# The ranks of the relation table move from a stage of their own into the first aggregation

## What was changed

The stage of the relation sort is gone. `aggregate` is replaced by `aggregate_and_rank`, which unrolls the aggregation over its 112 groups of four tiles and puts pieces of the relation sort behind groups: five counting masks behind each of groups 0 to 29, one base of 50 buckets behind each of groups 30 to 32, the two pieces of bucket numbers behind 34 and 35, two ranks behind each of groups 36 to 110, and the addresses at the end. Two products share a PSUM bank, since the counts and ranks take four banks. The scatters 328 to 415 of the first table run beside the GAT sort, behind 240 to 327.

```diff
@@ -478,88 +478,253 @@
         skip_runtime_bounds_check_because="a bucket is a count of starts below the tile")[1]
 
 
-def aggregate(nc, ph, cn, so, source, acc, weighted, transposed):
-
-
-    G, NG = 4, 4
+def aggregate_and_rank(nc, ph, cn, so, source, acc, s):
+
+
+    G, NG, H, R = 4, 4, 6, 4
     tiles, tab = so.tiles, so.tab
+    groups = tiles // G
     gath, hot = ph.sb("gath", [128, NG, G, D]), ph.sb("hot", [128, NG, G, P])
-    out_p = 128 if transposed else P
+    prod = [[ph.ps(f"prod{b}{i}", [128, 2, D]) for i in range(G // 2)] for b in range(2)]
...
+    s.load_columns(Phase(nc, ph.ctx, "co"))
+    c, nb, T, M = s.cols, s.nb, s.tiles, 50
+    NB = nb // M
...
+    key_h, hit = ph.sb("key_h", [128, c], F16), ph.sb("hit", [128, H, c], F16)
...
+    total = [ph.ps(f"total{g}", [128, 512]) for g in range(NB)]
+    small = ph.ps("small", [128, 512])
+    rank = total + [small]
...
+    COUNT, PLACE = 5, 2
+    first_base = nb // COUNT
+    first_number = first_base + NB + 1
+    first_rank = first_number + 2
+    last_rank = first_rank + nb // PLACE
...
+        @block.sync
+        def _(sp):
+            s.feed(sp)
+            s.clear(sp)
...
+            def one_hot(k, j):
+                t = k * G + j
...
+            def add_group(k):
+                numbers = tile_numbers(nc, "vector", so.tb, k * G, G)
+                dve.wait_ge(used[k % NG], k // NG + 1)
                 for j in range(G):
-                    one_hot(0, g, j)
-            with dve.Fori(0, rounds - 1) as r:
-                one_round(r, False)
-            one_round(rounds - 1, True)
+                    a = acc[:, bass.ds(numbers[j], 1), :].rearrange("p a f -> p (a f)")
+                    nc.vector.tensor_tensor(a, a, prod[k % 2][j // 2][0:P, j % 2, :], ALU.add).then_inc(summed, 1)
+                    if k + 2 < groups:
+                        one_hot(k + 2, j)
+                    dve.wait_ge(summed, k * G + j + 1)
+                dve.sem_inc(added[k % 2], 1)
+
+            def hit_of(n):
+
+                if n >= H:
+                    dve.wait_ge(hit_used, n - H + 1)
+                if n >= nb + H:
+                    dve.wait_ge(copied, n - nb - H + 1)
+                nc.vector.tensor_scalar(hit[:, n % H, :], key_h[:, :], float(n % nb), None, ALU.is_equal).then_inc(hit_made, 1)
+
+            def keys():
+
...
+                for h in range(2):
+                    nc.vector.tensor_copy(tri_2[:, h, :], cn["tri"][0:64, 0:64])
+                nc.vector.tensor_scalar(unit[0:64, :], cn["ident"][0:64, 0:M], 256.0, None, ALU.mult)
+                nc.vector.tensor_copy(unit[64:128, :], cn["ident"][64:128, 64:64 + M]).then_inc(formed, 1)
...
+                chain(nc.vector.memset(s.tab[:, :, :], 0))
+                nc.vector.memset(s.tab[:, :, 1].bitcast(F32), -1.0).then_inc(s.empty_ready, 1)
+                nc.vector.memset(pos[:, :], 0.0)
+                dve.wait_ge(s.loaded, 16 * s.n_loads)
+                chain(nc.vector.tensor_copy(key[:, :], s.col["key"][:, :]))
...
+                chain(nc.vector.tensor_copy(key_h[:, :], key[:, :]))
+                chain(nc.vector.tensor_copy(pos2[:, :], s.col["other"][:, :]))
+                chain(nc.vector.scalar_tensor_tensor(run[:, :], run[:, :], float(N), pos2[:, :], ALU.mult, ALU.add))
+                chain(nc.vector.tensor_copy(s.rec[:, :, 0], run[:, :]))
+                nc.vector.tensor_copy(recf[:, :, 1], loc[:, :])
+                chain(nc.vector.memset(pos2[:, :], 0.0))
+
+            def lots_of(g):
+
+                dve.wait_ge(hit_used, (g + 1) * M)
+                chain(nc.vector.tensor_tensor_scan(incl[:, :], ones_c[:, :], total[g][:, 0:c], 0.0, ALU.mult, ALU.add))
+                chain(nc.vector.tensor_scalar(lots[:, g:g + 1], incl[:, c - 1:c], 1.0 / 128, -127.0 / 256, ALU.mult, ALU.add))
+                whole(lots[:, g:g + 1])
+                chain(nc.vector.tensor_scalar(lots[:, g:g + 1], lots[:, g:g + 1], 1.0, None, ALU.add))
+                dve.sem_inc(lotted, 1)
+                chain(nc.vector.tensor_tensor(excl[:, :], incl[:, :], total[g][:, 0:c], ALU.subtract))
+
+            def bases_of(g):
+
+                dve.wait_ge(started, g + 1)
+                chain(nc.vector.tensor_copy(start[:, g:g + 1], small[:, g:g + 1]))
+                nc.vector.tensor_scalar(begun[:, g, :], cn["ramp"][0:M, 0:T], start[0:M, g:g + 1], None, ALU.is_ge)
+                chain(nc.vector.scalar_tensor_tensor(excl[:, :], start[:, g:g + 1].to_broadcast([128, c]), 128.0, excl[:, :],
+                                                     ALU.mult, ALU.add))
+                chain(nc.vector.tensor_scalar(high[:, :], excl[:, :], 1.0 / 256, -255.0 / 512, ALU.mult, ALU.add))
+                whole(high[:, :])
+                nc.vector.tensor_copy(bases[0:64, g, :], high[0:64, :])
+                chain(nc.vector.scalar_tensor_tensor(bases[64:128, g, :], high[64:128, :], -256.0, excl[64:128, :], ALU.mult, ALU.add))
+                dve.sem_inc(based, 1)
+
+            def number(i):
+                m = min(512, T - 512 * i)
+                dve.wait_ge(numbered, i + 1)
+                chain(nc.vector.tensor_scalar(s.tb[0:1, 512 * i:512 * i + m], small[0:1, 0:m], -1.0, None, ALU.add))
+                dve.sem_inc(based, 1)
+
+            def place(n):
+                dve.wait_ge(ranked, n + 1)
+                if n >= 2:
+                    dve.wait_ge(copied, n - 1)
+                nc.vector.copy_predicated((pos, pos2)[n % 2][:, :], hit[:, (nb + n) % H, :].bitcast(I16), rank[n % R][:, 0:c]).then_inc(copied, 1)
+
+            def addresses():
+                dve.wait_ge(copied, nb)
+                chain(nc.vector.tensor_tensor(pos[:, :], pos[:, :], pos2[:, :], ALU.add))
...
+                chain(nc.vector.tensor_copy(s.addr[:, :], run[:, :]))
+                dve.sem_inc(s.recs_ready, 1)
+
+            for k in range(2):
+                for j in range(G):
+                    one_hot(k, j)
+            keys()
+            for k in range(groups):
+                if first_rank + 1 < k <= last_rank + 1:
+                    for n in range((k - first_rank - 2) * PLACE, (k - first_rank - 1) * PLACE):
+                        place(n)
+                add_group(k)
+                if k < first_base:
+                    for n in range(k * COUNT, (k + 1) * COUNT):
+                        hit_of(n)
+                if first_base <= k < first_base + NB:
+                    lots_of(k - first_base)
+                if first_rank <= k < last_rank:
+                    for n in range((k - first_rank) * PLACE, (k - first_rank + 1) * PLACE):
+                        hit_of(nb + n)
+                if first_base <= k < first_base + NB:
+                    bases_of(k - first_base)
+                if first_number <= k < first_number + 2:
+                    number(k - first_number)
+            for n in range(nb - PLACE, nb):
+                place(n)
+            addresses()
 
         @block.tensor
         def _(pe):
...
+            def sums(k):
+                g = k % NG
+                pe.wait_ge(gathered[g], 16 * G * (k // NG + 1))
+                pe.wait_ge(hot_ready[g], k // NG + 1)
+                if k >= 2:
+                    pe.wait_ge(added[k % 2], k // 2)
+                for j in range(G):
+                    ins = nc.tensor.matmul(prod[k % 2][j // 2][0:P, j % 2, :], hot[:, g, j, :], gath[:, g, j, :], start=True, stop=True)
+                ins.then_inc(used[g], 1)
+
+            def count(n):
+                g, b = n // M, n % M
+                pe.wait_ge(hit_made, n + 1)
+                nc.tensor.matmul(total[g][:, 0:c], one_cols[:, M - 1 - b:M + 127 - b], hit[:, n % H, :],
+                                 start=(b == 0), stop=(b == M - 1)).then_inc(hit_used, 1)
+
+            def first_tile(g):
+                pe.wait_ge(lotted, g + 1)
...
+            def ranks(n):
+                g, b, to = n // M, n % M, rank[n % R][:, 0:c]
+                pe.wait_ge(hit_made, nb + n + 1)
+                if n >= R:
+                    pe.wait_ge(copied, n - R + 1)
+                nc.tensor.matmul(to, tri_h[:, :], hit[:, (nb + n) % H, :], start=True, stop=False).then_inc(hit_used, 1)
+                nc.tensor.matmul(to, unit[:, b:b + 1].to_broadcast([128, 128]), bases[:, g, :], start=False, stop=True).then_inc(ranked, 1)
+            for k in range(groups):
+                sums(k)
+                if k == 0:
+                    pe.wait_ge(formed, 1)
+                if 1 <= k <= first_base:
+                    for n in range((k - 1) * COUNT, k * COUNT):
+                        count(n)
+                if first_base <= k < first_base + NB:
+                    first_tile(k - first_base)
+                if first_number <= k < first_number + 2:
+                    numbers(k - first_number)
+                if k == first_rank:
+                    pe.wait_ge(based, NB + 2)
+                if first_rank < k <= last_rank:
```

(114 more changed lines are left out.)

## The program it belongs to

```python
def _L0_gnn_ref(x, weight, bias, rows, cols, vals):
    support = jnp.matmul(x, weight)
    msgs = vals[:, None] * support[cols]
    out = jax.ops.segment_sum(msgs, rows, num_segments=x.shape[0])
    return out + bias
...
def _L1_gnn_ref(x, edge_index, edge_types, ...):
    transformed = jnp.einsum('ni,rio->rno', x, W) + b[:, None, :]
    src, dst = (edge_index[0], edge_index[1])
    msgs = transformed[edge_types, src]
    agg = jnp.zeros((N_REL, num_nodes, D_OUT), x.dtype).at[edge_types, dst].add(msgs)
...
x = x + _L0_gnn_ref(xn, ...) + _L0_mix_ref(xn[None], ...)[0]
x = x + _L0_ffn_ref(_layernorm(x), ..., L0_ffn_edge_index)[0]      # a GAT gate, then experts
x = x + _L1_gnn_ref(xn, edge_index, edge_type_6, ...) + _L1_mix_ref(xn[None], ...)[0]
x = x + _L1_ffn_ref(_layernorm(x)[None], ...)[0]
```

## Baseline

| | before |
|---|---|
| median of three runs | 5378.46 us (5377.13 to 5383.42) |
| the profiled execution's time | 5377.93 us |
| its span | 5376.1 us |
| PE / DVE / ACT / POOL busy share of the span | 72% / 46% / 17% / 40% |
| granted TensorE clock, mean | 0.768 |
| aggregation: gathers of the first table | 448, from 845.3 to 1404.9 us |

### Profiler output for the unedited kernel

One profiled execution on the slowest core, in us unless ns is written; L12 is line 12 of the kernel. 1 busy time (PEld: TensorE's weight loads), 2 busy tenths in 40 slices (PEclk: granted clock), 3 DMA queues, 4 the chain that ended last, 5 costly groups with the idle time before them and its releaser, 6 DMA issues. The chain is left out here.

```text
span 5376.1 us, 75610 instructions
## 1 busy us (share of the span) xinstructions
PE 3847.5 (72%) x19144; PEld 2852.5 (53%) x19145; DVE 2487.8 (46%) x7462; ACT 918.5 (17%) x2168; POOL 2137.0 (40%) x2227
## 2 busy tenths in 40 slices
PE   2765475565449999649989567777678999739595
PEld 0552222343323329648975256666666767539485
DVE  4378796555426664552234355655652333230101
ACT  0200000000011112003431011111113333206242
POOL 2666245777567646536100146666650000000202
PEclk7977687777555555559999777777768999869797
DMA  1100002333300020000003233333691000050112
GB/s 48 25 2 4 10 2 80 105 105 105 50 8 13 11 8 1 1 14 22 0 28 102 88 93 95 92 96 92 90 83 18 5 6 5 22 169 0 37 31 67
DMA packets 185061, 246.31 MB, mean 46 GB/s; under 512 B 74917, under 2 KB 146497, under 8 KB 184087
## 3 DMA queue, kind: packets, MB, share of 16 engines
q0 software_dynamic: 91392, 146.81, 13.9%
q1 hardware_dynamic: 93591, 98.68, 6.0%
HBM read 192.10 MB, written 53.17 MB: 46 GB/s over the span
## 5 line engine op out<-in xcount | busy, mean ns | idle before, releaser
L1523 POOL DMA_INDIRECT r_gath<-transformed,tab_c x576 | 548.3, 952 | 407.4 <-PE r_prod L1664 252.5
L1664 PE MATMUL r_prod<-r_hot,r_gath 128*128 128x125 f32 x2304 | 413.9, 343 | 194.6 <-DVE r_hot L1576 144.3
L222 POOL DMA_INDIRECT table_ka<-ka_rec,ka_addr x416 | 405.7, 975 | 341.6 <-issue 125.0
L222 POOL DMA_INDIRECT table_wc<-wc_rec,wc_addr x416 | 406.8, 978 | 334.2 <-issue 125.6
L561 PE MATMUL ag_prod<-ag_gath,ag_hot 128*125 128x256 f32 x896 | 331.7, 534 | 259.0 <-DMA ag_gath<-support,ka_tab 259.0
L506 POOL DMA_INDIRECT ag_gath<-support,ka_tab x448 | 424.4, 947 | 231.0 <-issue 136.2
L1664 PEld LDWEIGHTS r_prod<-r_hot,r_gath 128*128 128x128 f32 x2304 | 379.8, 252 | 227.9 <-DVEq L1591 123.7
L561 PEld LDWEIGHTS ag_prod<-ag_gath,ag_hot 128*125 128x125 f32 x896 | 223.3, 261 | 367.0 <-issue 175.9
L2237 POOL DMA_INDIRECT by_expert<-f_nodes,f_pos x25 | 29.5, 1180 | 954.1 <-DVE f_pos L2212 946.8
L1585 DVE TENSOR_TENSOR r_sT<-r_sT,r_prod 128x250 f32 x576 | 239.5, 416 | 360.2 <-PE r_prod L1664 166.5
L948 POOL DMA_INDIRECT bm_gath<-gat_rows,kb_tab x288 | 271.6, 943 | 128.6 <-issue 73.8
(11 more groups left out here) (551 smaller groups left out, 7437.0 us busy)
## 6 DMA issues: line engine op xcount, KB each, us to landing
transformed<-c_tr SPq DMA_DIRECT2D x75, 250.0 KB
r_gath<-transformed,tab_c POOLq DMA_INDIRECT x576, 2.8
f_wd<-in_L_ffn_Wd_dram SPq DMA_DIRECT2D x8, 1024.0 KB
ag_gath<-support,ka_tab POOLq DMA_INDIRECT x448, 2.7
table_ka<-ka_rec,ka_addr POOLq DMA_INDIRECT x416, 2.1
table_wc<-wc_rec,wc_addr POOLq DMA_INDIRECT x416, 2.1
bm_gath<-gat_rows,kb_tab POOLq DMA_INDIRECT x288, 2.4
e_w<-in_L_ffn_W_dram SPq DMA_DIRECT2D x8, 512.0 KB
```

The costliest lines, as they stand in the source:

```text
L222: nc.gpsimd.indirect_dma_start(self.table, bass.IndirectOffsetOnAxis(ap=self.addr[:, c:c + 1], axis=0), self.rec[:, c, :], None).then_inc( ...
L1523: nc.gpsimd.indirect_dma_start(gath[:, b, t % G, :], None, source, bass.IndirectOffsetOnAxis(ap=tab[:, t, 0:1], axis=0)).then_inc(gathered ...
L1664: ins = nc.tensor.matmul(prod[g % 2][:, j, h * P:(h + 1) * P], gath[:, b, j, h * 128:(h + 1) * 128], hot[:, b, j, :], start=True, stop=True)
```

## A guess before measuring

The prediction took the relation sort as bound by VectorE and the aggregation by GpSimd's gathers. From 5378 us it took 180 for the earlier reload and added 50 for sorting that sticks out: 5248 us, range 5212 to 5300.

## Timing with the edit

The edit saved 2.6% of the run time.

| | before | after |
|---|---|---|
| median | 5377.8 us (4 runs) | 5240.14 us (4 runs) |
| ratio of the two | | 0.9744, 95% interval 0.9733 to 0.9756 |
| profiled execution: time, span | 5377.93, 5376.1 us | 5243.98, 5242.2 us |
| mean granted TensorE clock | 0.768 | 0.773 |
| reload of the first table issued | 839.2 us | 666.6 us |

The change makes the kernel 2.6% faster, 138 us. Going down the last three rows: the reload comes 172.6 us earlier, but the gating only 140.4 us, so the aggregation has become 32 us longer. Behind it both kernels do the same work (3950.2 and 3956.7 us to the end of the span).

A forecast was written before the change was run, and what follows sets the result against it.

The forecast's parts named there:

- about 23 us come back at once: Relation sort's stage: of 203 us removed, its scatters give part back; the reload starts near 659 us, 180 us earlier.
- stick out of the aggregation by 50 us: Aggregation: VectorE's sorting, 1.8 us for each of 112 groups, exceeds its idle time and lengthens the stage by 50 us.
- upper bound: Aggregation: if no bucket-number reading hides behind masks, 1.2 us a group are free, 130 us in all; about 70 stick out.
- If all of it hides: Aggregation: with bucket-number reading hidden behind queued masks, only chains with waits on other engines stick out, about 30 us.
- Nothing behind the aggregation changes: After the aggregation: its scatters wait for addresses that are ready in time, so later stages take no longer.
- The way to the other side: Aggregation: TensorE and VectorE queues wait for each other, 6.7 us a group for 5.0, 190 us more, 5390 us; slower 0.04.

## Looking back

### Why the prediction was right

The kernel went from 5377.8 to 5240.1 us (ratio 0.9744) where 5248 us had been forecast. The main cause of the gain is that a stage of 203 us, in which VectorE sorted and no gather ran, is gone: the reload behind it moved from 839.2 to 666.6 us, and VectorE does the same sorting, 167 us of work, in idle time of an aggregation whose pace is set by GpSimd's gathers, one each 1.25 us. The aggregation grew by only 32 us for it. With the sort put back as its own stage and only the new, unrolled form of the aggregation kept, the kernel took 5371.0 us, 1.0000 of the kernel before. Point by point:

- *The stage goes, and about 23 us come back at once, because its 88 scatters must now run behind the GAT sort's own.* Right in mechanism, 7 us too small: the GAT sort now ends when GpSimd ends, and the reload started at 666.6 us, not 659. With these scatters left out (and their edges missing) it started at 636.7 us, so they cost 29.9 us. Two of the 7 us are a later last scatter (it ends at 657.3 us, forecast 655), and five a longer end: 9.3 us pass between the last scatter's end and the reload, where landing and barrier had been put at 4. The kernel before had the price in its own trace: in the GAT gating a stage ends on scatters alone, the last one over at 1543.0 us, and the next stage starts at 1551.9 us, 8.9 us later. What fills these 9 us no row shows, and that stays open.
- *VectorE's 202 us of sorting stick out of the aggregation by 50 us, a mean of 30 and 70.* The aggregation grew by 32 us from the reload to the next stage. This is the term that was mis-sized, and its upper bound rested on two wrong readings. First, 202 us is the length of the old stage; VectorE was busy for 166.8 us of it and stood 23.6 us for the columns, so the sorting is 1.5 us a group and not 1.8. Second, 1.04 us of idle time ahead of one add, with no releaser named, was taken as a cost of reading bucket numbers in each of 112 groups. The row was real and not typical: ahead of 360 adds of the kernel before, in 90 groups, such idle time was 2.6 us in all. Over the whole aggregation after the change it is 8.0 us in 18 times, and 2.5 us more behind the three bases, not 116 us. An add at 1015.85 us, for one, starts right behind the copies of ranks, without idle time, so its numbers were read while VectorE was still busy with them; elsewhere the reading falls into a wait for TensorE, and that it costs nothing there is inferred from the totals. With two more masks put into each ranking group, 0.44 us of work, the kernel took 5239.1 us (0.9753 of the kernel before, against 0.9744; a VectorE without slack would have cost 33 us, 0.6%), and VectorE's idle time ahead of its adds fell by about what the masks added to its busy time (30.8 and 29.6 us between 900 and 1270 us).
- *If all of it hides, about 30 us stick out: the load of the columns at the start, three bases, the last addresses.* This bound was nearly the case: 22.1 us of the gathers' standstill came with the columns, 3.4 us with the bases, 4.8 us with the ranks and addresses at the end, 30.3 of the 32 us. With the columns loaded a stage earlier the long standstill vanished, the gathers took 566.0 us in place of 586.3, and the kernel took 5214.5 us (0.9711 of the kernel before).
- *Nothing behind the aggregation changes.* Right as far as the scatter between executions lets one see: from the start of the gating's statistics to the end it is 3950.2 us before and 3956.7 after, and 3946.0 to 3951.4 us in the four kernels that were tried.
- *The way to the other side: the in-order queues lock step and a group takes 6.7 us.* Did not happen; outside the two waits the gathers kept their 1.25 us each.

The two errors, 7 us too little for the scatters and 18 us too much for the aggregation, have opposite signs. That 5248 was only 8 us over is in part luck; the mechanism was right.

### What to carry to other kernels

A sort or another job of one engine can go into a stage whose pace another engine sets, as long as its work per group stays below the idle time per group of the engine that does it. Take the work from that engine's busy time in the old stage, and not from the stage's length. Count as idle, to begin with, all time in which the engine waits, and don't take a single "issue" gap for a cost of every group, but look at how much of the whole stage's idle time carries that label. What sticks out is what isn't spread: the first load that the moved job needs (bring it in a stage earlier), short chains in which two in-order engines wait for each other, and the job's tail. When the stage that goes had a side job of its own, ask where that one ends now: here it made GpSimd the last engine of a stage that VectorE used to end, for 30 us. And look in the trace for a stage that already ends in that way, to read what its end costs.

### What the runs showed of the hardware that had not been expected

TensorE's granted clock was higher with the sort's matmuls in the aggregation. Windows of the kernel before and of the one after in the steady part of the aggregation (busy us and instructions of each engine, then the granted clock, the DMA share and GB/s):

```profile
900.00:1350.00 450.00, 263.72 (x720) 178.03 (x720) 251.48 (x720) 0.00 (x0) 340.32 (x361) 0.75 0.37 105
```

```profile
900.00:1270.00 370.00, 255.09 (x880) 160.39 (x880) 308.36 (x883) 0.00 (x0) 273.03 (x288) 0.83 0.42 103
```

And the sums' matmuls of the kernel before over the whole stage:

```profile
L561 PE MATMUL ag_prod<-ag_gath,ag_hot x896: 379/631/792, 852.1 to 1420.9; 128*125 128x256 f32 x180
```

The mean granted clock, a mix of 1.2 and 2.4 GHz, was 0.75 with TensorE busy 59% of the time and 0.83 with the ranks in it at 69%; with the unrolled form but no sort it was 0.76, and 0.84 and 0.85 in the two other kernels with the ranks in it, the one with the columns loaded earlier and the one with the masks made twice. The median matmul of the sums fell from 631 to 379 ns in the whole stage (the mean from 534 to 466 ns), so each sum was over sooner although TensorE did more work. The gathers kept 1.25 us each at either clock. Whether the groups would have stayed at 5.0 us with the ranks in them and the lower clock was not tried. The page "TensorE: Matmul & The Clock Gate" of the Trainium skill, section "What's actually happening", has the low clock as the resting state, which activity lifts; these windows agree.

The loads of the sort's columns, from the first issue to VectorE's start, took 28 us in the stage that had them before and 35 us beside the gathers.
